# Writing out the orders of all engines of a fused attention and feed-forward layer as one plan

**Profiler page.** How to read it: one execution, slowest core, us unless ns; L and a number is a source line. 1 busy time by engine, 2 the same in 40 slices (tenths; PEclk the granted TensorE clock), 3 DMA queues, 4 the chain that set the end, 5 groups by cost and what they waited for, 6 DMA issues and landing times.

```text
span 143.9 us, 3726 instructions; the slowest of 8 cores (138.5 to 143.9 us)
## 1 busy us (share of the span) xinstructions
PE 125.7 (87%) x1306; PEld 110.3 (77%) x1306; DVE 104.0 (72%) x354; ACT 97.3 (68%) x244; POOL 84.7 (59%) x99
## 2 busy tenths in 40 slices
PE   5928989699987998999997999998579999999981
PEld 4626969488775987988896988986358987999981
DVE  0564995675977979999999999979793964523332
ACT  4166593069789898999996998893846895332330
POOL 3033089994958966977996986987623607900000
PEclk9995699999999999999999999999978999999999
DMA  3999999999999999998792889969950000000002
GB/s 103 221 260 309 352 295 335 303 342 333 307 347 294 353 326 278 325 266 282 216 324 68 269 241 305 325 257 284 295 223 5 0 0 5 2 0 5 0 0 73
DMA packets 8801, 30.67 MB, mean 213 GB/s; under 512 B 1104, under 2 KB 2000, under 8 KB 7504
## 3 DMA queue, kind: packets, MB, share of 16 engines
q1 hardware_dynamic: 8352, 30.28, 66.8%
q10 hardware_dynamic: 432, 0.16, 0.5%
HBM read 30.18 MB, written 0.26 MB: 212 GB/s over the span
## 4 chain that ended last, share of the span: by engine, by line
PE 44%; POOL 28%; issue 12%; DVE 6%; ACT 5%; DMA 3%; DVEq 0%; SPq 0%; POOLq 0%; ACTq 0%
PE ps_u L1262 9%; PE ps_u L1136 6%; POOL roped L883 5%; POOL turn L891 5%; POOL prob L902 4%; POOL roped L895 4%; PE ps_u L1033 4%; DMA x_all<-x 3%; PE ps_s L1071 3%; POOL turn_k L872 3%; PE ps_u L1048 3%; PE ps_pv L1293 3%; PE ps_u L1149 2%; PE ps_s L1293 2%; PE ps_u L1001 2%
## 5 line engine op out<-in xcount | busy, mean ns | idle before, releaser
L708 DVE SCALAR_TENSOR_TENSOR raw<-ps_u,unit_scale,raw 128x128 f32<-128x128 f32 x87 | 24.8, 342 | 2.7 <-ACT raw L414 2.0
L646 DVE SCALAR_TENSOR_TENSOR out_t<-ps_u,out_scale_m,out_t 128x128 f32<-128x128 f32 x84 | 22.9, 342 | 0.9 <-PE ps_u L1136 0.9
L1136 PE MATMUL ps_u<-heads_hi,wo 128*128 128x128 f16 x124 | 16.4, 222 | 1.4 <-ACT v_sb L377 1.2
L1033 PE MATMUL ps_u<-xn_hi,wq 128*128 128x128 f16 x116 | 16.3, 229 | 0.4 <-ACT wq L391 0.3
L1136 PE MATMUL ps_u<-heads_lo,wo 128*128 128x128 f16 x124 | 16.4, 222 | 0.0
L1033 PE MATMUL ps_u<-xn_lo,wq 128*128 128x128 f16 x116 | 16.3, 229 | 0.0
L902 POOL TENSOR_SCALAR prob<-prob,rinv 128x128 f32<-128x128 f32 (+1 forms) x24 | 9.7, 425 | 10.4 <-DVE rinv L729 8.4
L391 ACT ACTIVATE wq<-q_codes 128x1024 f16<-128x1024 int32 x15 | 15.5, 1058 | 0.0
L429 ACT ACTIVATE prob<-prob,least 128x128 f32<-128x128 f32 (+1 forms) x32 | 14.2, 446 | 0.6
L1136 PEld LDWEIGHTS ps_u<-heads_hi,wo 128*128 128x128 f16 x124 | 12.2, 99 | 3.0 <-issue 2.4
L1048 PE MATMUL ps_u<-wv,xn 128*128 128x128 f32 x112 | 14.0, 278 | 0.0
(11 more groups left out here) (147 smaller groups left out, 342.2 us busy)
## 6 DMA issues: line engine op xcount, KB each, us to landing
q_codes<-qc SPq DMA_DIRECT2D x16, 512.0 KB, 12.4
o_codes<-oc SPq DMA_DIRECT2D x8, 1024.0 KB, 8.0
v_codes<-vc SPq DMA_DIRECT2D x8, 512.0 KB, 12.7
k_codes<-kc SPq DMA_DIRECT2D x8, 256.0 KB, 10.3
down<-wd SPq DMA_DIRECT2D x7, 256.0 KB, 7.6
up<-wu SPq DMA_DIRECT2D x1, 1792.0 KB, 13.4
q_codes<-wg SPq DMA_DIRECT2D x1, 1792.0 KB, 12.7
x_all<-x SPq DMA_DIRECT2D x2, 256.0 KB, 4.1
```

Source lines behind the costliest of these rows:

```text
L646: dve.scalar_tensor_tensor(out=out_t[:, c, :], in0=out_bank(g, h)[:, kcols(c)], scalar=out_scale_m[:, c, HPG * g + h:HPG * g + h + 1], in1 ...
L708: dve.scalar_tensor_tensor(out=row, in0=halves_of(q_bank(g, h)[:, kcols(k)]), scalar=unit_scale[:, g, 1 + h, k:k + 1], in1=row, op0=ALU.mu ...
L1033: mm = pe.matmul(halves_of(q_bank(g, h)[:, kcols(k)]), wq[g % RING][:, h, k, :], halves_of(part[:, k, :])[:, :, 0:EARLY], start=part is xn ...
L1136: mm = pe.matmul(halves_of(out_bank(g, h)[:, kcols(c)]), wo[n][:, h, kcols(c)], part[n][:, h // 2, :, h % 2, :], start=part is heads_hi, s ...
```

**Starting point.**

- time, median of 2 runs: 145.52 us (145.06 to 145.98)
- the profiled execution's own time: 146.02 us
- its span on the slowest core (core 6): 143.9 us
- spans of all cores: 138.5 to 143.9 us
- TensorE busy: 125.7 us (87%)
- VectorE busy: 104.0 us (72%)
- ScalarE busy: 97.3 us (68%)
- GpSimd busy: 84.7 us (59%)
- DMA: 30.67 MB, mean 213 GB/s

**Computes.**

```python
def attn(h):                                   # h: 4 x 256 x 512, layer-normed
    q = h @ dequant(q_codes, q_scales)         # 32 heads of 128; (code - 8) * scale, one scale per 128 rows
    k = h @ dequant(k_codes, k_scales)         # 8 heads
    v = h @ dequant(v_codes, v_scales)
    q, k = rope(q), rope(k)
    scores = q @ k.T * 128 ** -0.5 + causal_mask
    return softmax(scores) @ v @ dequant(o_codes, o_scales)

x = x + attn(layernorm(x))
n = layernorm(x)
x = x + (silu(n @ W_gate.T) * (n @ W_up.T)) @ W_down.T     # 512 -> 1792 -> 512
```

**Modification.** The loop and the hand-written lists are replaced by one written-out list per engine. Waits for free PSUM banks leave the product functions and stand in TensorE's list as `after_...` calls. The banks come from a table per product and group. The residual is loaded into GpSimd's running sum instead of being a product of TensorE. The last group's values, heads and normalisation go by pairs of heads; group 6 is normalised by GpSimd instead of VectorE. The second token tile and the second half of the result use ScalarE's DMA queue. The rings of the hidden activations and of ScalarE's scaled outputs have three buffers instead of two. Of the filler products there are now 8 at the start (before 6), one set of 2 early (before two of 4), 6 at the norm (as before), and the one between the halves of the norm stands behind the last product. The weights of the network are loaded in the order down (first part), gate, up, down (rest), with a semaphore per part of down.

```diff
-VECTOR_NORMALISED = [LAST - 1, LAST]
-CLOCK_START, CLOCK_FIRST, CLOCK_NORM, CLOCK_HALVES = 6, 4, 6, 1
+CLOCK_START, CLOCK_FIRST, CLOCK_NORM, CLOCK_HALVES = 8, 2, 6, 1
 RING = 2
+H_RING = 3
+SCALED_RING = 3
-K_BANK = [0, 1]
-Q_BANK = [3, 4, 3, 2]
-V_BANK = 2
-FIRST_OUT_BANK, OUT_BANK = [0, 1, 2, 4], [2, 0, 1, 4]
+K_BANK = [[1, 5], [4, 1], [7, 1], [5, 3], [0, 6], [2, 4], [4, 7], [4, 6]]
+Q_BANK = [[2, 3, 0, 5], [7, 3, 0, 5], [2, 0, 1, 6], [7, 3, 1, 2], [1, 7, 6, 3], [2, 7, 0, 6], [5, 1, 7, 3], [2, 7, 0, 3]]
+V_BANK = [4, 5, 0, 6, 6, 0, 0, 6]
...
-                pe.wait_ge(t_copy, of_pair(LAST, 1))
-                pe.wait_ge(d_own, 16)
-                pe.matmul(sum_bank[:], ident[:], x_res, start=True, stop=False)
...
+                    else:
+                        pool.wait_ge(d_own, 16)
-                    pool.tensor_tensor(out_t_pool[:], out_t_pool[:], out_scaled[n % RING][:].rearrange("p c t -> p (c t)"),
+                    pool.tensor_tensor(out_t_pool[:], out_t_pool[:], out_scaled[n % SCALED_RING][:].rearrange("p c t -> p (c t)"),
                                        ALU.add).then_inc(o_sum, 1)
...
-                for i in range(HEAD + 1, GROUPS):
-                    g, s, o = i, i - 2, i - 3
-
-                    if s not in VECTOR_NORMALISED:
-                        normalise_probs(s)
-                    if g % 2 == 0:
-                        rope_even_keys(g // 2)
-                    else:
-                        rope_odd_keys(g // 2)
-                    if active(g + 1):
-                        cast_k(g + 1)
-                    rope_even_queries(g)
...
+                normalise_probs(1)
+                rope_even_queries(4)
+                normalise_probs(2)
+                rope_even_keys(2)
+                rope_odd_queries(4)
+                cast_k(6)
+                rope_odd_keys(2)
+                normalise_probs(3)
...
-                for i in range(HEAD + 1, GROUPS):
-                    b, s, o = i - 1, i - 2, i - 3
-                    q_unit(i, 0)
-                    q_unit(i, 1)
-                    output(o, 0)
-                    output(o, 1)
-                    transposes(s, 0)
...
+                q_unit(6, 1)
+                after_output(1, 1)
+                output(2, 0)
+                after_output(1, 3)
+                k_unit(6, 1)
+                after_transposes(3, 0)
+                output(2, 1)
+                after_q(5, 3)
+                values(3)
...
+                transposes(7, 1)
+                after_values(5)
+                values(7, 0)
+                after_output(5, 0)
+                output(5, 3)
...
+                sum_of(0)
+                sum_of(2)
+                sum_of(1)
+                after_output(7, 0)
+                keep_clock_up(0, CLOCK_NORM)
+                columns_2(0)
+                columns_2(1)
+                gate_up(0)
+                gate_up(1)
+                gate_up(2)
+                gate_up(3)
+                gate_up(4)
+                gate_up(5)
+                down(0)
+                down(1)
+                down(2)
+                down(3)
+                gate_up(6)
+                gate_up(7)
+                down(4)
+                down(5)
+                down(6)
+                down(7)
+                keep_clock_up(4, CLOCK_HALVES)
```

More of the change, by code:

```diff
@@ L41 @@
 LAST = GROUPS - 1
[L43 to L47, removed]
-VECTOR_NORMALISED = [LAST - 1, LAST]
+VECTOR_HEADS = [
[3 rows of a table added]
+SCALED = [
+    (0, 2), (1, 2), (2, 2), (3, 2), (4, 2), (5, 2), (6, 0), (6, 1),
+    (6, 2), (7, 1)]
+SUMMED = 9
 TINY = 1e-30
@@ L56 @@
 HALF = HID // 2
-DOWN_LOADS = [[slice(2 * c, 2 * c + 2) for c in part] for part in (range(4), range(4, 7))]
-DOWN_LOADED = sum(len(part) for part in DOWN_LOADS)
-DOWN_LAG = 1
+DOWN_LOADED = 7
 DOWN_EARLY = 4
@@ L97, in ring @@
             return [sb(f"{name}{i}", shape, dt) for i in range(n)]
[L100 to L106, removed]
+        ps = [whole.enter_context(nc.psum_tensor(f"ps{i}", [P, 512], F32)) for i in range(8)]
+        row_banks = [ps[5], ps[6]]
+        xn2_banks = [ps[5], ps[4]]
+        y_banks = [ps[7], ps[6]]
+        sum_bank = ps[SUM_BANK]
         ident = sb("ident", [P, P], F32)
@@ L344, in _ @@
                 load_q(2, 1)
+                load_q(3, 0)
+                load_table(mask[:], causal, d_mask)
+                load_k(3)
+                load_table(out_scale[:], os_, d_os)
+                load_k(4)
                 load_v(1)
-                sp.dma_start(mask[:], causal).then_inc(d_mask, 16)
+                load_q(3, 1)
+                load_q(4, 0)
                 load_v(2)
[L348 to L371, removed]
+                load_k(5)
@@ new lines, in _ @@
+                load_q(4, 1)
+                load_o(0)
+                load_q(5, 0)
+                load_v(3)
+                load_v(4)
+                load_o(1)
+                load_q(5, 1)
+                load_k(6)
+                load_q(6, 0)
+                load_o(2)
+                load_table(out_t_pool[:].rearrange("p (c t) -> p c t", c=KT), x_own, d_own)
+                load_q(6, 1)
+                load_k(7)
+                load_q(7, 0)
+                load_o(3)
+                load_v(5)
@@ new lines, in _ @@
+                v_to_sbuf(3)
+                cast_q(5, 1)
+                scale_output(0)
+                heads_to_sbuf(2)
+                cast_o(1, 1)
+                cast_q(6, 0)
+                v_to_sbuf(4)
+                scale_output(1)
+                cast_o(2, 0)
+                first_q(5, 2)
+                first_k(6)
+                prob_t_to_sbuf(3, 0)
+                first_q(5, 3)
+                exps(4, 0)
+                prob_t_to_sbuf(3, 1)
+                cast_q(6, 1)
@@ new lines, in _ @@
+                exps(4, 1)
+                first_q(6, 0)
+                heads_to_sbuf(3)
+                first_q(6, 1)
+                cast_o(2, 1)
+                first_k(7)
+                exps(5, 0)
+                cast_o(3, 0)
+                scale_output(2)
+                prob_t_to_sbuf(4, 0)
+                first_q(6, 2)
+                exps(5, 1)
+                first_q(6, 3)
+                cast_q(7, 0)
+                prob_t_to_sbuf(4, 1)
+                cast_o(3, 1)
+                first_q(7, 0)
@@ new lines, in _ @@
+                v_to_sbuf(5)
+                first_q(7, 1)
+                prob_t_to_sbuf(5, 0)
+                cast_q(7, 1)
+                scale_output(3)
+                prob_t_to_sbuf(5, 1)
+                first_q(7, 2)
+                heads_to_sbuf(4)
+                first_q(7, 3)
+                cast_o(4, 0)
+                cast_o(4, 1)
+                cast_o(5, 0)
+                cast_o(5, 1)
+                exps(6, 0)
+                heads_to_sbuf(5)
+                v_to_sbuf(6)
@@ new lines, in _ @@
+                exps(6, 1)
+                scale_output(4)
+                exps(7, 0)
+                exps(7, 1)
+                prob_t_to_sbuf(6, 0)
+                v_to_sbuf(7)
+                prob_t_to_sbuf(6, 1)
+                prob_t_to_sbuf(7, 0)
+                heads_to_sbuf(6)
+                scale_output(5)
+                heads_to_sbuf(7, 0)
+                prob_t_to_sbuf(7, 1)
+                scale_output(6)
+                scale_output(7)
+                heads_to_sbuf(7, 1)
@@ new lines, in _ @@
+                scale_output(8)
+                scale_output(9)
+                probe(2, ACT.Sqrt)
+                cast_down(0)
+                root(TILES, 1)
+                normed_2(0)
+                normed_2(1)
+                cast_down(1)
+                probe(3, ACT.Silu)
+                silu(0)
+                cast_down(2)
+                cast_down(3)
+                silu(1)
+                hidden_hi(0)
+                silu(2)
+                hidden_hi(1)
+                rest()
@@ new lines, in _ @@
+                statistics(0, [x_all[:, t, :] for t in range(TILES)])
+                inverse_deviation(0, TILES)
+                normalise(0, x_all[:, 0, :], row_bufs[0])
+                normalise(1, x_all[:, 1, :], row_bufs[1])
+                lo(0)
+                lo(1)
+                largest_v_scale_inverse()
+                terms_k(0)
+                other_terms_q(0, 0)
+                terms_k(1)
+                output_scales()
+                other_terms_q(0, 1)
+                v_weights(0)
@@ new lines, in _ @@
+                other_terms_q(1, 0)
+                other_terms_q(1, 1)
+                terms_k(2)
+                other_terms_q(2, 0)
+                maxima(0, 0)
+                maxima(0, 1)
+                maxima(1, 0)
+                maxima(1, 1)
+                inverse_sums(0)
+                terms_k(3)
+                v_weights(1)
+                other_terms_q(2, 1)
+                other_term_k(4, 1)
+                other_terms_q(3, 0)
+                other_term_k(4, 2)
```

(291 more changed lines are left out.)

864 lines of the change are left out of this document (382 added, 482 removed), and 3 rows, old and new, of the table VECTOR_HEADS.

**Predicted.** The bound was taken to change by stage, with TensorE busy 125.7 of 143.9 us and some 18 us idle. Gains of 0.9 + 0.4 + 1.0 + 2.0 + 0.7 + 0.5 = 5.5 us gave 140.0 us, range 136.5 to 144.5.

**Outcome.** The edit cost 2.2% of the run time.

| | before | changed |
|---|---|---|
| time, median | 145.17 us (10 runs) | 148.27 us (11 runs) |
| ratio | 1 | 1.0218, 95% interval 1.0191 to 1.0246 |
| the profiled execution's own time | 146.02 us | 148.63 us |
| its spans, all cores | 138.5 to 143.9 us | 144.0 to 146.8 us |
| TensorE busy, slowest core | 125.7 us | 119.8 us |

The kernel became 2.2% slower. TensorE's busy times in the table are of two different cores, 6 and 7. On core 5 TensorE was busy 123.4 us before and 122.6 us in the changed kernel, while the span rose from 139.1 to 146.2 us: the loss is waiting.

A forecast was written before the change was run, and what follows sets the result against it.

The forecast's parts named there:

- The freer orders before 55 us: Before 55 us, where TensorE has idle time: the freer orders were to give 0.5 us.
- removed fillers: Early in the kernel: six fewer filler products of 0.43 us each, counted as 1 us of 2.6, since some cover idle time.
- The counter-case: Guessed times of a fixed order fail; a late load or GpSimd's longer list stalls all: 149 us; chance 0.08 slower by over 2%.
- the longer list of GpSimd: Part of the 149 us case: GpSimd, on the chain from 52 to 77 us with gaps, stalls all at once.
- The last group by pairs: Last group: work by pairs of heads, other normalisation on GpSimd, 2 us with the recovered clock.
- the residual's product: On the chain of waits: the product bringing in the residual goes for certain, 0.91 us, summed as 0.9.
- The filler between the halves of the norm: Filler product between the norm's halves: goes for certain, 0.43 us, summed as 0.4.
- The end of the network: Last chunk's product and copy, open about 0.9 us: gate-and-up products issued ahead and a ring of three hide 0.7 us.
- The full DMA share in the first stretch: From 12 to 55 us: DMA share of 1.00 and 0.99, cited for the 149 us case of a late load.

**Why the prediction was wrong.**

The forecast was a gain of 5.5 us to 140.0 us, in a range of 136.5 to 144.5; the kernel took 148.27 us, 3.1 us more than before. The main cause of the outcome is two operations of VectorE that the new list puts ahead of work that was ready, each behind a small load that lands late. The largest value scale stands before the first norm's statistics and waits to 11.25 us (the first normalisation starts 6.9 us late on the slowest core). The product with the output scales stands before the last query terms of group 0, the first four query heads, and waits until its load lands at 27 to 30 us.

With both put back where they were in the kernel before, the changed kernel took 141.92 us against 145.97 us, a ratio of 0.974. With the value scale alone put back it took 149.25 us, a ratio of 1.027: the second wait grew from 2.2 to 9.8 us. With the output scales alone put back the time is not settled (147.48 to 159.27 us in four executions), but GpSimd's first multiplication of the odd queries (its tile is `turn`) still began at 29.0 to 30.5 us, against 22.3 to 25.0 before. The two loads are under way side by side from early in the kernel, the wait for either is enough to hold this first `turn` to 29 us or later, and only with both waits removed does it start at 20.0 to 24.6 us.

In the changed kernel most of the delay stands behind the first wait: on core 5 the first normalisation starts 7.7 us later than before and the first `turn` 8.5 us later. TensorE's granted clock was also lower there (0.67 from 12 to 30 us against 0.91); what share of the loss is the clock's was not separated.

The stretches on core 5, from milestones of the three traces (in us):

| stretch | before | changed | changed, both waits removed |
|---|---|---|---|
| start to GpSimd's first `turn` | 22.7 | 31.2 | 20.9 |
| first to last `turn` | 68.7 | 66.3 | 66.7 |
| last `turn` to end of the residual sum | 20.2 | 21.8 | 21.8 |
| sum to first gate product | 4.1 | 4.5 | 4.0 |
| feed-forward network to its result | 20.4 | 19.5 | 19.5 |
| result to end of the span | 3.0 | 3.0 | 2.9 |
| span | 139.1 | 146.2 | 135.8 |

Point by point:

- "The freer orders before 55 us should give 0.5 us", and removed fillers 1 us: this is the step that failed. The sum took the early stage as a place of small gains and had no term for operations that wait for loads and were moved forward; on core 5 it lost 8.5 us before the first `turn`. Without the two waits the same stretch is 1.8 us shorter than before on core 5, so there was a gain behind the waits, though on the slowest core of that run the first `turn` (24.6 us) is no earlier than before. The fillers were counted as six fewer; six fewer stand behind the first norm, but two more at the start. What they and the freer orders each gave was not tried.
- The counter-case named the right kind of danger: a fixed order whose times don't hold, a late load that stalls all engines, 149 us. Its 149 us were not worked out from anything, so that they lie near 148.27 us is luck, and the longer list of GpSimd, named beside the late load, was not the cause: the kernel with both waits removed has the same list and took 141.92 us. The case got too small a chance because no load was checked against its reader. The changed kernel has `largest_v_scale()`, which waits for `d_vs`, at the head of VectorE's list, and `output_scales()`, which waits for `d_os`, between terms of groups 0 and 1. The trace before already had the landing of the output scales: 64 KB, 16.1 us after an issue at 12.9 us, so at 29.0 us, in its table of DMA issues up to 30 us (line, KB, us to landing):

```profile
out_scale<-os SPq DMA_DIRECT2D x1, 64.0 KB, 16.1
v_scale_all<-vs_all ACTq DMA_DIRECT2D x1, 16.0 KB, 4.8
```

- The last group by pairs was to give 2 us, and the residual's product 0.9 us. This failed too. From the last `turn` to the end of the sum the stretch became 1.6 us longer (21.8 against 20.2 us), with or without the two waits. VectorE's 1.59 us of normalisation and the 0.91 us product did leave the chain, but it now runs over ScalarE's scaling of the last heads and GpSimd's last sum, 1.04 + 1.05 + 1.27 us one behind the other. GpSimd's list has other work around its last `turn` now, so the bounds of this stretch are not quite the same: from the first `turn` to the end of the sum core 5 took 88.9 us before, 88.1 us in the changed kernel and 88.5 us without the two waits. Of the 2.9 us forecast for this part at most 0.8 us are there, and which of the edits gave or cost what was not tried.
- The filler between the halves of the norm (0.43 us) was counted as gained. Without the two waits the stretch from the sum to the first gate product went from 4.07 to 4.01 us: TensorE then waits 0.6 us for ScalarE's copy of the normed rows, so the filler had stood in idle time and its term was worth nothing.
- The end of the network was right: 0.7 us forecast for hiding the last chunk's product and copy behind other products, 0.9 us measured on core 5 (20.40 to 19.47 us). Before, the two stood open for 0.87 us there; in the later kernels TensorE's products run on without that gap.
- The full DMA share in the first stretch, which the counter-case pointed to, does not tell the kernels apart: from 12 to 30 us it stays at 1.00 in all three, while TensorE's products there go from 137 to 78 and back to 145 on core 5. What counted was which load an engine waits for.

The cores' spans explain why 7.1 us more on core 5 are only 3.1 us more in the time: the time goes by the slowest core, and the cores lie 5.4 us apart before (138.5 to 143.9 us), 2.8 us in the changed kernel. Core 5 is among the fastest before and the second slowest in the changed kernel; the median of the eight spans rose by 5.2 us (140.0 to 145.2 us). The slowest core before had a granted clock of 0.86 from 100 to 112 us, where core 5 had 1.00. Why that core is throttled there is not shown by any run.

The Trainium skill's "Perfetto Trace Analysis" (section "Optimization Strategy") advises to find the gaps of the engine that matters and the semaphore behind each gap, and to make that dependency start sooner. By that rule the trace agrees, with an addition from the runs: putting back the operation behind the 11.3 us gap only widened the next gap from 2.2 to 9.8 us, so gaps of one engine that end on loads have to be looked at together.

**What to carry to other kernels.**

When an order is rewritten, take every operation that waits for a load, and set its new place against the landing time of that load in the trace, not against its size; a table that is needed late belongs late in every in-order list, however cheap the operation is. When undoing one suspected wait brings nothing, read the same engine's next wait before dropping the theory: two waits that run side by side hide each other, and only the run with both removed tells. Price the start of a pipeline as fully as its steady state, since a delay there is carried to the end: 8.5 us at the first `turn` were still 7.1 us at the end.

**What was not expected of the hardware.**

- The size of a load said little of its landing. The 16 KB of value scales took 8.1 to 9.6 us over the cores of the changed kernel, behind a 256 KB tile and the 64 KB identity on ScalarE's queue, and 3.5 to 5.2 us before, behind the identity alone; the 64 KB of output scales took 13.7 to 18.0 us in the traces, with a DMA share of 0.96 to 1.01 from 12 to 30 us.
- A second queue brought the tokens no earlier: with one tile on each of two queues both were there at 4.3 to 6.4 us over the cores, with both on SyncE's queue at 4.5 to 6.2 us, though the second was issued 0.4 us later. The Trainium skill's "DMA: Bandwidth & Descriptors" (section "Issuing engines are not separate DMA queues") says that transfers started by different engines run on the same 16 DMA engines and interleave, so that a second issuing engine saves only the time to start them. The trace agrees.
- After TensorE had stood still for 8.3 us ahead of its first transposes (5.9 to 8.6 us over the cores), the granted clock between 12 and 30 us was 0.72 on the slowest core and 0.62 to 0.75 over all eight; with both waits removed the idle time was at most 2.8 us and the clock 0.87 to 1.00. So the long idle time was followed by products of which a part ran at the lower of the two levels (1.2 instead of 2.4 GHz). With the value scale alone put back the idle time ahead of the transposes was at most 2.8 us as well and the clock still 0.70 to 0.85, with the wait for the output scales behind it, so the idle time ahead of the transposes is not the whole account.
